# Keeping one-hots of places in memory, and shifting work between VectorE and ScalarE in a graph attention layer

### What does this kernel compute?

```python
# second layer: messages summed by destination, then a GRU cell
msg = h[edge_src] + relvectors[edge_rel]
red = segment_sum(msg, edge_dst)
# fourth layer, run twice (H = 4 heads of C = 64 channels)
e = (edge_attr @ We + be).reshape(-1, H, C)
k_j = k[src] + e
alpha = einsum('ehc,ehc->eh', q[dst], k_j) / sqrt(C)
ex = exp(alpha - segment_max(alpha, dst)[dst])
alpha = ex / (segment_sum(ex, dst)[dst] + EPS)
out = segment_sum((v[src] + e) * alpha[..., None], dst) + x @ Ws + bs
```

### Which lines change?

In `aggregate1` ScalarE now loads the destinations of each group, makes the transposed one-hot matrix of eight tiles in two activations (|d - p|, then relu(1 - x)) and stores it as float32 to a new table in device memory; the ring of gathered rows there goes from 32 to 24 tiles. In both attention layers a DMA loads `ohT` from that table (three buffers) in place of the destinations, and VectorE's comparison is gone. Pairs 4, 5 and 6 of each eight are plain, where 4 and 6 were. Of every second group of eight tiles VectorE weighs one head and ScalarE three, where each weighed two.

```diff
--- before.py
+++ after.py
@@ -99,6 +99,7 @@
         f_tab = dram("f_tab", [2, EA])
         tail_tab = dram("tail_tab", [2 * P, ED])
         attrT_tab = dram("attrT_tab", [ED, EA * P])
+        place_tab = dram("place_tab", [P, EA * P])
         attr = a["edge_attr_128"]
 
         H = sb("H", [P, NT, F])
@@ -763,25 +764,30 @@
             oh_ready, products, added, at_ready, at_taken, fix_in, fix_out, dv = [sem("a1_" + n) for n in names]
             xt_ready, xt_taken, gh_ready, gh_taken = [sem("a1_" + n) for n in "xt_ready xt_taken gh_ready gh_taken".split()]
             gh_out = [sem(f"a1_gh_out{u}") for u in range(2)]
+            place_out = [sem(f"a1_place_out{u}") for u in range(2)]
+            lo_in, apart, placed = [sem("a1_" + n) for n in "lo_in apart placed".split()]
             WIN1 = 3
+            RA1 = 24
             AC = F + NREL
             with ExitStack() as scope:
-                grow = held(scope, "grow1", [P, RA, AC])
+                grow = held(scope, "grow1", [P, RA1, AC])
                 oh = held(scope, "oh1", [P, 2, HB, P])
                 arow = held(scope, "arow", [P, 2, HB, ED])
                 aT = held(scope, "aT1", [ED, 2, HB * P])
                 afix = held(scope, "afix", [P, ED])
                 xT = held(scope, "xTh", [P, 2, 2, P])
                 gh = held(scope, "gh", [P, 2, 768])
+                lo_b = held(scope, "lob1", [P, HB * P], BF16)
+                places = held(scope, "places1", [P, 2, HB * P])
                 wprod = held(scope, "wprod2", [P, 2, F])
                 with nc.Block() as block:
                     @block.gpsimd
                     def _(pool):
                         for t in range(ET):
-                            if t >= RA:
-                                pool.wait_ge(products, t - RA + 1)
-                            nc.gpsimd.indirect_dma_start(out=grow[:, t % RA, 0:F], out_offset=None, in_=x_tab,
-                                                         in_offset=bass.IndirectOffsetOnAxis(ap=srcT[:, t:t + 1], axis=0)).then_inc(g_ready[t % RA], 16)
+                            if t >= RA1:
+                                pool.wait_ge(products, t - RA1 + 1)
+                            nc.gpsimd.indirect_dma_start(out=grow[:, t % RA1, 0:F], out_offset=None, in_=x_tab,
+                                                         in_offset=bass.IndirectOffsetOnAxis(ap=srcT[:, t:t + 1], axis=0)).then_inc(g_ready[t % RA1], 16)
 
                     @block.sync
                     def _(sp):
@@ -812,7 +818,7 @@
                     @block.vector
                     def _(dve):
                         def one_hots(g):
-                            s0 = g * HB % RA
+                            s0 = g * HB % RA1
                             if g >= 2:
                                 dve.wait_ge(products, (g - 1) * HB)
                             nc.vector.tensor_tensor(oh[:, g % 2, :, :], numbers[:, 0:P].unsqueeze(1).broadcast_to([P, HB, P]),
@@ -865,17 +871,40 @@
                                 act.wait_ge(aT_out[g % 2], g // 2 * 16)
                             nc.scalar.copy(aT[:, g % 2, half * 512:(half + 1) * 512], PS[6 + half][:, :]).then_inc(at_taken, 1)
 
+                        def load_destinations(g):
+                            nc.scalar.dma_start(lo_b[:, :], lo_tab[g * HB * P:(g + 1) * HB * P].unsqueeze(0).broadcast_to([P, HB * P])).then_inc(lo_in, 16)
+
+                        def place_destinations(g):
+
+                            act.wait_ge(lo_in, (g + 1) * 16)
+                            if g >= 2:
+                                act.wait_ge(place_out[g % 2], g // 2 * 16)
+                            nc.scalar.activation(places[:, g % 2, :], lo_b[:, :], ACT.Abs, bias=iota_p[:, 0:1], scale=-1.0).then_inc(apart, 1)
+                            act.wait_ge(apart, g + 1)
+                            nc.scalar.activation(places[:, g % 2, :], places[:, g % 2, :], ACT.Relu, bias=ones[:, 0:1], scale=-1.0).then_inc(placed, 1)
+                            if g + 1 < NH:
+                                load_destinations(g + 1)
+
+                        def store_places(g):
+                            act.wait_ge(placed, g + 1)
+                            nc.scalar.dma_start(place_tab[:, g * HB * P:(g + 1) * HB * P], places[:, g % 2, :]).then_inc(place_out[g % 2], 16)
+
+                        load_destinations(0)
                         for half in range(2):
                             take_transposed(0, half)
                         for g in range(NH):
                             if g + 1 < NH:
                                 take_transposed(g + 1, 0)
+                            place_destinations(g)
                             if g % 2 == 0 and g // 2 < NT:
                                 n = g // 2
                                 act.wait_ge(xt_ready, n + 1)
                                 nc.scalar.copy(xT[:, n % 2, :, :], PS[5][:, F:512].rearrange("p (k c) -> p k c", k=2)).then_inc(xt_taken, 1)
                             if g + 1 < NH:
                                 take_transposed(g + 1, 1)
+                            store_places(g)
+                        for u in range(2):
+                            act.wait_ge(place_out[u], (NH + 1 - u) // 2 * 16)
                         act.wait_ge(at_ready, 2 * NH + 1)
                         act.wait_ge(aT_out[0], (NH + 1) // 2 * 16)
                         nc.scalar.copy(aT[:, 0, 0:P], PS[6][:, 0:P]).then_inc(at_taken, 1)
@@ -912,10 +941,10 @@
                             pe.wait_ge(oh_ready, g + 1)
                             for u in range(HB):
                                 t = g * HB + u
-                                pe.wait_ge(g_ready[t % RA], gathered(t, RA))
+                                pe.wait_ge(g_ready[t % RA1], gathered(t, RA1))
                                 if t >= WIN1:
                                     pe.wait_ge(added, t - WIN1 + 1)
-                                nc.tensor.matmul(PS[t % WIN1][:, 0:AC], oh[:, g % 2, u, :], grow[:, t % RA, :], start=True, stop=True).then_inc(products, 1)
+                                nc.tensor.matmul(PS[t % WIN1][:, 0:AC], oh[:, g % 2, u, :], grow[:, t % RA1, :], start=True, stop=True).then_inc(products, 1)
                                 if u % 4 == 3 and g + 1 < NH:
                                     transposes(g + 1, u // 4)
                                 if g % 2 == 0 and g // 2 < NT:
@@ -927,7 +956,7 @@
                                     pe.wait_ge(fix_in, 16)
                                     pe.wait_ge(at_taken, 2 * NH)
                                     nc.tensor.transpose(PS[6][:, 0:P], afix[:, :], ident[:, :]).then_inc(at_ready, 1)
-            gathers_done(ET, RA)
+            gathers_done(ET, RA1)
 
         def finish1():
             names = """c_ready c_taken xt_ready xt_taken mm_ready mm_taken sig_ready tanh_ask tanh_ready var_ready std_ready x_ready z_used t2_ready t2_taken
@@ -1692,12 +1721,16 @@
 
         UB = 40
         AHEAD = 5
-        DVE_HEADS = 2
+
+        def dve_heads(g):
+
+            return 2 - g % 2
+
         WIN3 = 3
 
         def plain(p):
 
-            return p % 8 in (4, 6)
+            return p % 8 in (4, 5, 6)
 
         def plains(p):
 
@@ -1713,10 +1746,10 @@
 
         def attend(layer):
             tag = f"t{layer}"
-            names = "lo_in0 lo_in1 lo_in2 at_in0 at_in1 at_in2 oht_ready oh_ready e_ready filled q_ready q_used sums_done msg_ready act_ready products added zeroed k_added v_added dve act".split()
-            (lo_in0, lo_in1, lo_in2, at_in0, at_in1, at_in2, oht_ready, oh_ready, e_ready, filled, q_ready, q_used, sums_done, msg_ready, act_ready,
+            names = "oht_in0 oht_in1 oht_in2 at_in0 at_in1 at_in2 oh_ready e_ready filled q_ready q_used sums_done msg_ready act_ready products added zeroed k_added v_added dve act".split()
+            (oht_in0, oht_in1, oht_in2, at_in0, at_in1, at_in2, oh_ready, e_ready, filled, q_ready, q_used, sums_done, msg_ready, act_ready,
              products, added, zeroed, k_added, v_added, dv, ac) = [sem(f"{tag}_{n}") for n in names]
-            lo_in, at_in = (lo_in0, lo_in1, lo_in2), (at_in0, at_in1, at_in2)
+            oht_in, at_in = (oht_in0, oht_in1, oht_in2), (at_in0, at_in1, at_in2)
             edge_pairs, place = edge_order()
             with ExitStack() as scope:
                 kv = held(scope, f"{tag}_kv", [P, UB, KVW])
@@ -1724,8 +1757,7 @@
                 ks = held(scope, f"{tag}_ks", [P, 2, 2, F])
                 aT = held(scope, f"{tag}_aT", [ED, 3, HB * P])
                 oh = held(scope, f"{tag}_oh", [P, 2, HB, P])
-                ohT = held(scope, f"{tag}_ohT", [P, 2, HB * P])
-                lo_b = held(scope, f"{tag}_lob", [P, 3, HB * P], BF16)
+                ohT = held(scope, f"{tag}_ohT", [P, 3, HB * P])
                 sm = RunningSoftmax(scope, f"{tag}s", H3, None)
                 with nc.Block() as block:
```

(26 more changed lines are left out.)

### What does the profiler show before the change?

The page is one execution under the profiler, slowest core; times in us unless marked ns, Lnnn a source line. Parts: engine busy times, 40 slices in busy tenths (PEclk is TensorE's granted clock), DMA queues, the critical chain, the costliest instruction groups (busy, mean ns, idle before and its releaser), DMA issues. The chain is left out here.

```text
span 4006.5 us, 53382 instructions
## 1 busy us (share of the span) xinstructions
PE 3025.9 (76%) x11623; PEld 2109.6 (53%) x11623; DVE 2830.5 (71%) x7343; ACT 1996.2 (50%) x5861; POOL 2548.0 (64%) x2236
## 2 busy tenths in 40 slices
PE   5676763777777837888758788888888688888883
PEld 4444542444444525555534566666653466666662
DVE  4556556555553637777764899999986599999997
ACT  3445453111111423333342688787871378787875
POOL 4777772777773037777701887878840587788880
PEclk7877776999998957666669999999989899999996
DMA  4655444777775134544415999999954899999992
GB/s 141 137 132 131 133 127 106 236 230 229 232 229 135 53 99 131 133 132 133 116 38 169 202 214 199 210 197 212 200 117 146 202 203 205 202 206 204 209 194 77
DMA packets 368823, 661.09 MB, mean 165 GB/s; under 512 B 62675, under 2 KB 165060, under 8 KB 368517
## 3 DMA queue, kind: packets, MB, share of 16 engines
q0 software_dynamic: 176384, 406.78, 48.7%
q1 hardware_dynamic: 188020, 247.08, 19.6%
q10 hardware_dynamic: 4112, 3.83, 0.3%
HBM read 582.15 MB, written 75.33 MB: 164 GB/s over the span
## 5 line engine op out<-in xcount | busy, mean ns | idle before, releaser
L1743 POOL DMA_INDIRECT t_kv<-kv_tab,srcT x664 | 1032.6, 1555 | 359.4 <-ACT t_kv L1877 179.9
L1328 POOL DMA_INDIRECT grow<-h_tab,srcT x440 | 419.0, 952 | 202.2 <-issue 103.0
L1955 PE MATMUL bank<-t_kv,t_oh 128*128 128x260 f32 x1760 | 490.8, 403 | 75.0 <-ACT t_oh L1888 71.0
L484 POOL DMA_INDIRECT grow<-h_tab,srcT x440 | 419.9, 954 | 164.6 <-issue 98.1
L783 POOL DMA_INDIRECT grow<-x_tab,srcT x440 | 416.4, 946 | 153.5 <-issue 94.8
L1926 PE MATMUL bank<-we,t_aT 128*128 128x256 f32 x1760 | 493.3, 417 | 18.6 <-DMA t_aT<-attrT_tab 17.1
L1937 PE MATMUL bank<-H,t_ohT 128*128 x1760 | 472.5, 393 | 16.8 <-DVE t_ks L1783 16.6
L1909 ACT ACTIVATE t_kv<-t_kv 128x64 f32<-128x64 f32 x1760 | 461.6, 333 | 0.2 <-DVE t_kv L1799 0.2
L1831 DVE TENSOR_TENSOR acc<-acc,bank 128x260 f32 x880 | 361.3, 411 | 62.9 <-PE bank L1955 58.4
L1955 PEld LDWEIGHTS bank<-t_kv,t_oh 128*128 128x128 f32 x1760 | 315.7, 194 | 165.6 <-ACT t_oh L1888 92.4
L918 PE MATMUL bank<-grow,oh 128*128 128x272 f32 x880 | 297.0, 448 | 139.3 <-DMA grow<-x_tab,srcT 89.2
(11 more groups left out here) (401 smaller groups left out, 5269.8 us busy)
## 6 DMA issues: line engine op xcount, KB each, us to landing
t_aT<-attrT_tab SPq DMA_DIRECT2D x110, 512.0 KB, 8.2
lob<-lo_tab SPq DMA_DIRECT2D x110, 256.0 KB
arow<-in_edge_attr SPq DMA_DIRECT2D x440, 64.0 KB
attrT_tab<-aT SPq DMA_DIRECT2D x55, 512.0 KB
t_lob<-lo_tab SPq DMA_DIRECT2D x110, 256.0 KB
grow<-h_tab,srcT POOLq DMA_INDIRECT x880, 2.8
t_kv<-kv_tab,srcT POOLq DMA_INDIRECT x880, 6.5
kv_tab<-kv SPq DMA_DIRECT2D x8, 1290.0 KB, 5.1
```

What stands on the lines that cost most here:

```text
L484: nc.gpsimd.indirect_dma_start(out=grow[:, t % RA, :], out_offset=None, in_=h_tab, in_offset=bass.IndirectOffsetOnAxis(ap=srcT[:, t:t + 1] ...
L1328: nc.gpsimd.indirect_dma_start(out=grow[:, t % R2, :], out_offset=None, in_=h2_tab, in_offset=bass.IndirectOffsetOnAxis(ap=srcT[:, t:t + 1 ...
L1743: nc.gpsimd.indirect_dma_start(out=kv[:, u, :], out_offset=None, in_=kv_tab, in_offset=row, compute_op=ALU.add).then_inc(g_ready[u], 16)
L1955: nc.tensor.matmul(PS[4 + t % WIN3][:, 0:LHW], oh[:, t // HB % 2, t % HB, :], kv[:, t % UB, F:KVW], start=True, stop=True).then_inc(produc ...
```

### What were the times without the change?

| what | value |
|---|---|
| median of 3 runs | 4005.65 us (4000.5 to 4006.22) |
| profiled execution, its own time | 4008.25 us |
| its span in the profile | 4006.5 us |
| granted TensorE clock over the span | 0.851 of full speed |
| TensorE matmul busy | 3025.9 us (76%) |
| VectorE busy | 2830.5 us (71%) |
| GpSimd busy | 2548.0 us (64%) |
| ScalarE busy | 1996.2 us (50%) |

### What was expected?

The prediction took VectorE to bound the attention layers; -22 us there, +4 us in the second aggregation and about even for the wider loads summed to -18 us, giving 3988 us, range 3940 to 4035.

### Did it help?

Run time stayed within half a per cent, up by 0.23%.

The changed kernel takes 4014.62 us (median of 23 runs, 3995.76 to 4028.99) against 4005.83 us before (24 runs, 3999.21 to 4012.04). The ratio is 1.0023, 95% interval [1.0013, 1.0033]: slower by a quarter of a per cent. The changed kernel's times also spread more.

What follows compares the result with a forecast made beforehand.

Steps and rivals of the forecast that it cites:

- VectorE sets the pace of the layers: Attention layers: VectorE, 93.5 us busy of 100, is the bound; no VectorE row there waits for a gather.
- The wider loads are paid by cheaper gathers, about even: Attention layers: loads of double width are offset by cheaper gathers, about even.
- the strongest way to the other side: DMA engines limit: aggregation stretched 5% (+28 us), layers gain nothing, 4032 us; slower overall was given 0.29.
- VectorE's work falls by 0.8 us per 16 tiles, and half of that is lost to waits: Attention layers: VectorE's work -0.8 us of 28.6 per sixteen tiles, half counted: 0.4 us x 55 batches = -22 us.
- ScalarE's 1.5 us of further work: Attention layers, per sixteen tiles: ScalarE gains eight weighings and loses two copies, +1.5 us.
- a wait of a few hundred ns before the plain pairs: Attention layers: VectorE's idle time is a wait of a few hundred ns for TensorE before the plain pairs.
- the further wait of 0.3 us: Attention layers: a third plain pair adds another wait of about 0.3 us.
- ScalarE's 83% busy: Attention layers: ScalarE, 83.5 us busy of 100, goes from 83% to about 89% with the added work.
- The second aggregation loses 4 us: Second aggregation: 0.77 MB more per eight tiles takes DMA share from 0.75 to about 1.0; ScalarE has room; +4 us.

### Why was the prediction wrong?

The forecast was 3988 us, 18 us faster: -22 us in the attention layers and +4 us in the second aggregation. The kernel became 0.23% slower. The main cause is in the layers: the third plain pair puts back on VectorE nearly all that moving the one-hots to memory takes off, 0.86 of 1.01 us per 16 tiles. (A plain pair is a pair of tiles whose edge term VectorE adds itself.) The shift of heads, which should have tipped the balance, gives nothing. What is left in the layers, 5 us, is less than the 13.5 us that the second aggregation loses with the added traffic. A period below is the time of 16 tiles in a layer, about 28.3 us before, from one rescaling of VectorE's sums to the next.

1. *VectorE sets the pace of the layers.* Right for the kernel before. With the one-hots from memory alone VectorE's busy time per period of the second layer fell from 25.77 to 24.66 us and the period from 28.34 to 27.33 us, the mean of both layers; the program took 3957 us, 1.15% less than before. But GpSimd, which the prediction did not count, is close behind. Busy or issuing gathers it filled 473.6 of 500 us before, so by estimate only about 1.5 us of a period were to be had from VectorE's work; with the one-hots alone it filled 495.0 us.

2. *The wider loads are paid by cheaper gathers, about even; the strongest way to the other side is that the DMA engines limit.* The same run settles it: wider loads, no cheaper gathers, a DMA share of 1.03, and still faster. So the DMA engines were not the limit of the layers, at a share of 0.99 before. The Trainium skill, in "Perfetto Trace Analysis", section "Identifying the Most-Contended Engine", says that occupancy misleads for DMA, since there are 16 engines. This trace agrees: the share rose from 0.99 to 1.03 as the period fell by 3.6%. (The 4032 us of that other way are a small slip: 28 us on top of 4005.65 make 4034.)

3. *VectorE's work falls by 0.8 us per 16 tiles, and half of that is lost to waits.* This is the step that failed. The sum was made from VectorE's work alone, with a guess for its waits, and ScalarE's 1.5 us of further work stood in it at nothing. Per period of the second layer VectorE's work fell from 25.77 to 25.23 us, -0.55 us in place of -0.8, and its idle time grew from 2.60 to 2.91 us, +0.31 us. So the period became 0.24 us shorter there and 0.04 us in the first layer, 7 us in 54 periods where 22 were forecast. The prediction took VectorE's idle time for a wait of a few hundred ns before the plain pairs. That is a mean over all of them: from 3300 to 3700 us the trace before has 8.2 us there in five waits, and 11.3 us more before the additions to the sums.

4. *Which part brought the waits.* With three plain pairs and two heads throughout the period is 28.19 us, that of the whole change: the third plain pair alone undoes 0.86 of the 1.01 us. It does so by VectorE's work (24.66 to 25.66 us per period); the further wait of 0.3 us that the prediction put on it did not come. With the shift of heads and two plain pairs the period is 27.83 us: ScalarE's eight further weighings make it 0.50 us longer, though VectorE has 0.38 us less to do. On top of the third plain pair the shift changes nothing in the profiles (28.19 to 28.20 us); by the medians, each against the kernel before, it costs about 6 us, with intervals that overlap. In the whole change VectorE has 0.44 us less to do than without the shift (25.66 to 25.23 us, second layer), but it is idle for 0.39 us more: of 500 us it waits 36.8 us in place of 28.2 us for TensorE's scatter and edge terms. The prediction had read ScalarE's 83% busy as room for 1.5 us more. But ScalarE works in order, and in the softmax it stands still until VectorE has finished: 68.7 of 500 us in the kernel before, and 51.1 us even with the shift and two plain pairs, when it is busy for 87% of the time. TensorE and GpSimd then waited 52 us for ScalarE in place of 29 us with the one-hots alone, and VectorE 41.6 us for TensorE in place of 28.0 us. That ScalarE's work reaches VectorE through TensorE in this way is read from the waits; no run took one of these waits away by itself. The Trainium skill, in "Perfetto Trace Analysis", section "Optimizing Scalar/DVE Operations", says that offloading work to ScalarE may make sense when VectorE is saturated. Here no run agrees: the offload cost 0.50 us per period or gained nothing.

5. *Where in the batch ScalarE's heads lie* was my first reason after the result. With three heads for ScalarE in the even groups in place of the odd ones the kernel took 4018.7 us, no better. That reason is wrong.

6. *The second aggregation loses 4 us.* It lost 13.5 us (553.9 to 567.4 us from first to last addition); this is the second term that was mis-sized. The prediction looked at the share of the DMA engines, which stayed below 1 (0.94), and not at what TensorE waits for in order. GpSimd's gathers took 549.2 us before and after. Before, TensorE kept up with them and waited 88.1 us for gathered rows, which was its room. Loading destinations and storing one-hots makes the loads of edge attributes late (52.8 us of waits), and ScalarE's copy comes late too (23.8 us), where the trace of the kernel before lists neither wait. Only 4.1 us of the wait for gathered rows are left, and TensorE ends further behind: the last addition starts 28.2 us after the last gather, where it was 14.6 us. With ScalarE's two activations per group kept and the traffic taken away 78.4 us of that wait are left, and the stage took 550.3 us, no loss; so the traffic is needed for the loss, and neither the activations nor the shorter ring of gathered rows is enough. With the traffic kept and the activations taken away 39.9 us are left, and it took 557.4 us. That traffic and activations together use up TensorE's room is read from these waits. What the loss comes to stays open: the same aggregation code took 567.4, 568.7, 568.7 and 568.8 us in four profiles, but 558.2 us in a fifth, that of the one-hots alone, with 1.0 us of the wait for gathered rows left. Had that one taken as long as the others, its kernel's lead of 49 us would be about 10 us smaller; its layers are 54 us faster by the first and last of their 28 batches (27.0 and 27.4 us).

7. Together: +13.5 us in the aggregation, -5 us behind it, +9 us in the profile and +8.8 us between the medians. With two plain pairs and two heads as before, the one-hots from memory are a gain of 1.15%.

### What carries over to other kernels?

When a change takes work from the busiest engine and gives it other work in the same step, judge the parts one by one: here one part was worth 1.0 us of 28.3 and a second took 0.86 back. Before an in-order engine is given more, see which of its waits it cannot use: 83% busy was not 17% free, since 68.7 of 500 us went to waits inside a chain of dependent steps. A stage with room on its compute engines can still pay for added traffic where an in-order engine waits for a load that shares the DMA engines: here TensorE had 88 us of waiting for gathers to spare in the stage, and new waits of 77 us used nearly all of it.

### What did the runs show of the hardware?

The DMA share of a stretch can read 0.99 and then 1.03 with a period shorter by 3.6%, so it was not the limit that it looked like. With the one-hots alone GpSimd's busy time and issue filled 495.0 of 500 us: an accumulating gather holds it for 1.54 us (median; the kernel before and the changed one show the same), a plain one for 0.98 us with two plain pairs in eight and 0.95 us with three, and about 0.3 us of issue comes on each.
